# A four-layer spectral network with attention and experts: a new opening stage, weight negation on GpSimd, mode stores on two queues

## What was changed

In the opening, the zeroing of v is gone, and the local product of the first layer reads only the five loaded rows of each half. The image and grid rows of v are sent as ten DMAs by GpSimd at the start. Eight constant tables go to the ScalarE queue, and the first matmuls wait only for the four tables that they read. The first transform works on halves of 64 partitions, and the row tile hat becomes four row tiles of 16 partitions each (at partitions 0, 32, 64 and 96), with its sixteen row copies shared by SyncE and ScalarE and the evictions shared by ScalarE and VectorE. The weights of columns 4 to 11 of the first layer are all issued right after the row copies. The negation of all twelve columns of the first layer, and of eight columns of each later layer, moves from VectorE to GpSimd; VectorE negates the other four of a later layer, now after its share of the last modes. The mode stores of phase_a are issued half by SyncE and half by GpSimd.

```diff
             if l == 0:
-                return [{0: W[:, 0], 1: W[:, 1], 2: spot(XBr, 0, 768), 3: spot(XBr, 768, 768), 4: W[:, 2], 5: W[:, 3],
-                         6: spot(phase, 3072, 768), 7: spot(phase, 3840, 768), 8: spot(phase, 4608, 768),
-                         9: spot(phase, 5376, 768), 10: W[:, 0], 11: W[:, 1]}[ky]]
+                return [W[:, (0, 1, 9, 10).index(ky)] if ky in (0, 1, 9, 10) else
+                        spot(XBr, 768 * (ky == 5), 768) if ky in (2, 5) else
+                        spot(phase, {3: 1536, 4: 2304, 6: 3072, 7: 3840, 8: 4608, 11: 5376}[ky], 768)]
             if ky == 3:
                 return [spot(st, 0, 384), spot(XBr, 1152, 384)]
...
-        xts = phase[0:SY, 4608:6656]
-        hat = phase[0:16, 0:B * M * M]
+        xts = phase[:, 4608:5632]
+        NR = 8 * M * M
         Gy = S[:, 0, 0:384].rearrange("p (r m) -> p r m", r=2)
         Gx = st[0:8 * M, 0:192]
-        fx2, pT, pb, fy1 = S[:, 1, 0:192].rearrange("p (r n) -> p r n", r=2), S[:, 1, 192:320], S[0:16, 1, 320:448], S[0:SY, 1, 448:472]
+        fx2, pT, pb, fy1 = S[:, 1, 0:192].rearrange("p (r n) -> p r n", r=2), S[:, 1, 192:320], S[:, 1, 320:448], S[:, 1, 448:472]
 
...
+        def hat_rows(eng, two):
+
+            for part in range(4):
+                for image in range(2):
+                    r, o = 32 * (2 * image + two) + part, two * 96 + image * 48 + part * M
+                    eng.dma_start(phase[r:r + 1, 0:NR].rearrange("p (n m) -> p n m", m=M), Gx[:, o:o + M]).then_inc(hat_in, 16)
+
         @block.sync
         def _(sp):
             sp.dma_start(xts, xt).then_inc(xt_in, 16)
-            for dst, src in ((fy1, tables[4]), (fx2, tables[5].rearrange("p (r n) -> p r n", r=2)), (pT, pint), (pb, pblk),
-                             (fy[:, :], tables[0]), (fx[:, :], tables[1]), (ix[:, :], tables[2]), (iy[:, :], tables[3]),
-                             (ident[:, :], tables[7]), (avg[:, :], tables[8]), (qs[:, 0:64], qblk), (qbias, qb)):
-                sp.dma_start(dst, src).then_inc(consts, 16)
-            sp.dma_start(hat[4:16].rearrange("p (b n) -> p b n", b=B),
-                         tables[6].unsqueeze(1).broadcast_to([12, B, M * M])).then_inc(hat_in, 16)
+            for dst, src in ((fy1, tables[4]), (fx2, tables[5].rearrange("p (r n) -> p r n", r=2)), (pT, pint), (pb, pblk)):
+                sp.dma_start(dst, src).then_inc(first_in, 16)
             sp.dma_start(lps[:, :], lp[0]).then_inc(lp_loaded, 16)
+            for r in range(4):
+                sp.dma_start(phase[32 * r + 4:32 * r + 16, 0:NR].rearrange("p (b n) -> p b n", b=8),
+                             tables[6].unsqueeze(1).broadcast_to([12, 8, M * M])).then_inc(hat_in, 16)
             sp.wait_ge(primed, 4)
 
...
             def first():
-                weights(0, range(6))
+                weights(0, range(4))
 
                 sp.wait_ge(xxe_done, 1)
-                for part in range(4):
-                    for two in range(2):
-                        for image in range(2):
-                            b0 = image * NJ + two * 8
-                            o = two * 96 + image * 48 + part * M
-                            sp.dma_start(hat[part:part + 1, b0 * M * M:(b0 + 8) * M * M].rearrange("p (n m) -> p n m", m=M),
-                                         Gx[:, o:o + M]).then_inc(hat_in, 16)
-
-                weights(0, (8, 9))
-
-                sp.wait_ge(x0_done, 9)
-                weights(0, (6, 7))
-
-                sp.wait_ge(mix_done, 2)
-                weights(0, (10, 11))
+                hat_rows(sp, 0)
+                weights(0, range(4, M))
 
...
-                            for h in range(4 if i < G // 2 - 1 else 2):
+                            for h in range(2):
...
-            pool.memset(v[:, 0:G * NPOS // 4], 0.0).then_inc(v_zero, 1)
+            for half in range(2):
+                for row in range(5):
+                    src = x.rearrange("(g q) n -> q g n", q=Q)[2 * half + row] if row < 2 else grid[row - 2]
+                    pool.dma_start(v[64 * half + row:64 * half + row + 1, :].rearrange("p (g n) -> p g n", g=G),
+                                   src.unsqueeze(0)).then_inc(v_in, 16)
             pool.memset(Yr[:, :], 0.0).then_inc(zeroed, 1)
...
+            def negate(l, kys):
+                for ky in kys:
+                    slots = wslots(l, ky)
+                    pool.wait_ge(w_loaded[ky], 16 * (l + 1) if ky != 3 else 32 * l + 16)
+                    for a in slots:
+                        for h in range(2):
+                            wi = a[64 * h + 32:64 * h + 64, :, 0:32]
+                            neg = pool.tensor_scalar(wi, wi, -1.0, None, ALU.mult)
+                    neg.then_inc(w_neg, 1)
+                pool.wait_ge(w_neg, M + 8 * l)
+
             def phase_a(a):
-
-                pool.wait_ge(f2e_done, (a + 1) * 2 * (G - 1))
-                for q in range(Q):
-                    for h in range(2, 4):
-                        pool.dma_start(X[32 * h:32 * h + 32, (G - 2) * Q + q], F2o[1][32 * q:32 * q + 32, 0, h]).then_inc(x_pool, 16)
-
+                negate(a + 1, (0, 1, 2, 3, 8, 9, 10, 11))
+                for i in range(G // 2):
+                    for gs in ((2 * i, 2 * i + 1),) if i < G // 2 - 1 else ((2 * i,),):
+                        pool.wait_ge(f2e_done, a * 2 * (G - 1) + 2 * gs[-1] + 2)
+                        for q in range(Q):
+                            for h in range(2, 4):
+                                b, n = gs[0] * Q + q, len(gs)
+                                pool.dma_start(X[32 * h:32 * h + 32, b:b + Q * (n - 1) + 1:Q].rearrange("p b k m -> p b (k m)"),
+                                               F2o[i % 2][32 * q:32 * q + 32, 0:n, h].rearrange("p s k m -> p s (k m)")
+                                               ).then_inc(x_pool[i % 2], 16)
+
+            negate(0, range(M))
...
-            pe.wait_ge(consts, 16 * NCONST)
+            pe.wait_ge(first_in, 64)
...
-                for p in range(NJ):
-                    mm = pe.matmul(ps[:, 0, KR * p:KR * p + KR], xts[:, 128 * p:128 * p + 128], fy1, start=True, stop=True)
+                for p in range(NJ // 2):
+                    for odd in range(2):
+                        rows = slice(64 * odd, 64 * odd + 64)
+                        mm = pe.matmul(ps[:, odd, KR * p:KR * p + KR], xts[rows, 128 * p:128 * p + 128], fy1[rows], start=True, stop=True)
                 mm.then_inc(xy_done, 1)
 
                 pe.wait_ge(lp_loaded, 16)
                 pe.matmul(ps[:, 2, 0:128], pT, wblk, start=True, stop=True).then_inc(fold_done, 1)
                 pe.wait_ge(xye_done, 1)
+                pe.wait_ge(xyd_done, 1)
                 for two in range(2):
                     for ri in range(2):
-                        mm = pe.matmul(ps[0:96, 1, 192 * two:192 * two + 96], Gy[:, ri, 96 * two:96 * two + 96], fx2[:, ri],
+                        mm = pe.matmul(ps[0:96, 3, 192 * two:192 * two + 96], Gy[:, ri, 96 * two:96 * two + 96], fx2[:, ri],
                                        start=ri == 0, stop=ri == 1)
                 mm.then_inc(xx_done, 1)
-                pe.wait_ge(hat_in, 17 * 16)
-                for c in range(9):
-                    if c >= 5:
-                        pe.wait_ge(x0e_done, c - 4)
-                    pe.matmul(ps[:, 3 + c % 5, :], pb, hat[:, 512 * c:512 * c + 512], start=True, stop=True).then_inc(x0_done, 1)
                 pe.wait_ge(folded, 1)
-                pe.wait_ge(x0e_done, 9)
+                pe.wait_ge(hat_in, 20 * 16)
+                for j in range(3):
+                    if j == 2:
+                        pe.wait_ge(x0e_done, 2)
+                        pe.wait_ge(x0d_done, 2)
+                    for r in range(4):
+                        rows = slice(32 * r, 32 * r + 16)
+                        pe.matmul(ps[:, 4 * (1 - j % 2) + r, 0:384], pb[rows], phase[rows, 384 * j:384 * j + 384],
+                                  start=True, stop=True).then_inc(x0_done, 1)
+                pe.wait_ge(x0e_done, 6)
+                pe.wait_ge(x0d_done, 6)
+                pe.wait_ge(consts, 16 * NCONST)
...
-                    pe.wait_ge(w_neg, l * M + 2 * p + 2)
+                    if l > 0 and p in (2, 3):
+                        pe.wait_ge(w_neg_late, 4 * (l - 1) + 2 * p - 2)
+                    else:
+                        pe.wait_ge(w_neg, 2 * p + 2 if l == 0 else M + 8 * (l - 1) + 2 * p + (2 if p < 2 else -2))
...
-                            rows = slice(64 * half, 64 * half + 64)
+                            cols = slice(64 * half, 64 * half + 64)
+                            rows = cols if l > 0 else slice(64 * half, 64 * half + 5)
                             o = 64 * (half ^ turned)
-                            pe.matmul(ps[o:o + 64, OP[n % 4], :], wblk[rows, rows], v[rows, g * NPOS + n * 512:g * NPOS + n * 512 + 512],
```

(103 more changed lines are left out.)

## What the kernel has to compute

```python
h = concatenate([x, gx, gy], axis=-1)          # x is (32, 64, 64, 1), gx and gy a fixed grid
v = h @ p_w + p_b                              # 32 channels
v = transpose(v, (0, 3, 1, 2))
for i in range(4):                             # four spectral layers
    x_ft = rfft2(v)
    out1 = einsum('bixy,ioxy->boxy', x_ft[:, :, :12, :12], W1)   # complex weights
    out2 = einsum('bixy,ioxy->boxy', x_ft[:, :, -12:, :12], W2)
    x1 = irfft2(out_ft, s=(64, 64))            # out_ft: zeros but for out1 and out2
    x2 = einsum('bcxy,cd->bdxy', v, w_w[i]) + w_b[i]
    v = batch_norm(x1 + x2)
    if i < 3: v = relu(v)
h = concatenate([einsum('bcxy,cu->bxyu', v, q_w) + q_b, txt], axis=1)
h = h + attention(layernorm(h))
h = h + experts(layernorm(h))                  # shared expert and top 2 of 8
```

## Baseline

| What | Before |
|---|---|
| median of the runs | 1427.85 us |
| profiled execution, its own time | 1424.89 us |
| span of its trace | 1423.1 us |
| PE busy | 1055.8 us (74%) |
| DVE busy | 876.4 us (62%) |
| ACT busy | 723.6 us (51%) |
| POOL busy | 241.7 us (17%) |
| mean granted TensorE clock, share of full | 0.888 |
| weight load of 384 KB into phase, issue to landing | 3.7 us, median of 19 |
| POOL copy L470 | 871 ns mean, 64 times |

### Its profile

One profiled execution on the slowest core, in us unless ns is written; L12 is line 12 of the kernel. 1 busy time (PEld: TensorE's weight loads), 2 busy tenths in 40 slices (PEclk: granted clock), 3 DMA queues, 4 the chain that ended last, 5 costly groups with the idle time before them and its releaser, 6 DMA issues.

```text
span 1423.1 us, 35427 instructions
## 1 busy us (share of the span) xinstructions
PE 1055.8 (74%) x14397; PEld 695.3 (49%) x14397; DVE 876.4 (62%) x1371; ACT 723.6 (51%) x1358; POOL 241.7 (17%) x225
## 2 busy tenths in 40 slices
PE   2079979959979789889699728207994605999997
PEld 2046659846669666579566403005762403233333
DVE  5047889968889878899778833792116497021221
ACT  0036758846758656678566524102223313766663
POOL 2002000111000111000121112072003630123232
PEclk9999989989989999989899879656777756999999
DMA  4110020110021200021200200400000000243332
GB/s 134 31 48 3 2 91 20 39 52 3 2 92 26 82 3 3 2 93 36 72 2 3 58 19 0 191 22 0 0 0 1 0 0 0 72 78 74 72 71 41
DMA packets 47097, 54.65 MB, mean 38 GB/s; under 512 B 20630, under 2 KB 34310, under 8 KB 46470
## 3 DMA queue, kind: packets, MB, share of 16 engines
q1 hardware_dynamic: 45276, 48.57, 12.7%
q10 hardware_dynamic: 918, 3.67, 0.9%
q0 software_dynamic: 768, 0.44, 0.1%
HBM read 44.02 MB, written 1.82 MB: 32 GB/s over the span
## 4 chain that ended last, share of the span: by engine, by line
PE 39%; DVE 24%; issue 17%; POOL 7%; SPq 6%; DMA 4%; ACT 3%; POOLq 0%; DVEq 0%; ACTq 0%
PE ps L734 9%; PE ps L744 6%; PE ps L722 4%; PE ps L710 4%; DVE S L1289 4%; DVE phase L1289 4%; DVE v L1285 4%; SPq L380 3%; DMA phase<-st 3%; PE ps L854 3%; PE ps L857 2%; DVE v L1503 2%; PE ps L689 2%; PE ps L625 2%; POOL v L547 2%
## 5 line engine op out<-in xcount | busy, mean ns | idle before, releaser
L1349 DVE BATCH_NORM_STATS2 st<-v 128x6 f32<-128x512 f32 x256 | 163.6, 682 | 44.4 <-ACT v L1116 44.4
L1116 ACT ACTIVATE v<-ps,sm 128x512 f32<-128x512 f32 x192 | 116.1, 686 | 69.4 <-PE ps L744 69.3
L1259 ACT ACTIVATE v<-ps,XB 128x512 f32<-128x512 f32 x192 | 116.1, 689 | 69.0 <-PE ps L931 69.0
L625 PE MATMUL ps<-ident,v 128*128 128x128 f32 x768 | 126.7, 292 | 19.4 <-DVE v L1285 19.3
L1603 DVE SCALAR_TENSOR_TENSOR v<-ps,Yr,v 128x512 f32<-128x512 f32 x48 | 36.0, 751 | 166.6 <-PE ps L962 141.2
L734 PE MATMUL ps<-v,lps 64*64 64x512 f32 x1024 | 125.1, 604 | 1.9 <-ACT v L1116 1.9
L470 POOL COPY XB<-phase 128x512 f32<-128x512 f32 (+1 forms) x64 | 53.7, 871 | 342.1 <-DVE phase L1325 181.1
L744 PEld LDWEIGHTS ps<-iy,S 64*128 64x128 f16 x3072 | 85.9, 94 | 49.0 <-DVE S L1330 48.7
L931 PE MATMUL ps<-v 128*128 (+1 forms) x432 | 104.5, 383 | 0.5 <-DVE v L1549 0.5
L744 PE MATMUL ps<-iy,S 64*128 64x128 f16 x3072 | 96.9, 217 | 0.0
L625 PEld LDWEIGHTS ps<-ident,v 128*128 128x128 f32 x768 | 85.8, 146 | 22.7 <-DVE v L1285 22.4
(11 more groups left out here) (251 smaller groups left out, 2348.8 us busy)
## 6 DMA issues: line engine op xcount, KB each, us to landing
v<-masks SPq DMA_DIRECT2D x24, 512.0 KB, 8.1
phase<-in_fw SPq DMA_DIRECT2D x19, 384.0 KB, 3.7
W<-in_fw SPq DMA_DIRECT2D x18, 384.0 KB, 6.3
v<-norms SPq DMA_DIRECT2D x2, 3072.0 KB, 12.5
Xr<-Yr SPq DMA_DIRECT2D x96, 36.0 KB, 1.9
phase<-in_fw ACTq DMA_DIRECT2D x6, 384.0 KB, 4.4
Xr<-XB SPq DMA_DIRECT2D x48, 36.0 KB, 1.9
W<-in_w SPq DMA_DIRECT2D x2, 576.0 KB, 6.9
```

Of the source, the lines that this page charges most:

```text
L625: mm = pe.transpose(ps[:, TP[n % 4], 128 * j:128 * j + 128], src, ident[:, :])
L1116: act.activation(v[:, o:o + 512], ps[:, OP[c % 4], :], ACT.Identity, bias=bw if l > 0 else wb).then_inc(oe_done, 1)
L1259: act.activation(hid[:, e, 512 * fh:512 * fh + 512], ps[:, m % 4, :], ACT.Gelu, bias=B1[:, m:m + 1], scale=1.0 / WS).then_inc(gelu_done, 1)
L1349: dve.bn_stats(st[:, (g * 8 + c) * 6:(g * 8 + c) * 6 + 6], v[:, o:o + 512]).then_inc(bs_done, 1)
```

## Expected

The prediction took waits, not work, to bound the opening and the start of mix in later layers: 1428 - 48 (opening) - 18 (three later layers) = 1362 us, range 1342 to 1390 us.

## Measured

Faster: a run takes 2.5% less time than it did.

The changed kernel takes 1392.42 us (median, 1386.51 to 1396.85) against 1427.25 us for the kernel before in the same comparison. The ratio is 0.9752, with a 95% interval of 0.971 to 0.9794. It is faster by 34.8 us, where 66 us were forecast. The profiled execution took 1386.51 us with a span of 1384.6 us, against 1424.89 and 1423.1 us before.

A forecast was written before the change was run, and what follows sets the result against it.

The forecast's parts named there:

- the later layers: In each of three later layers, mix starts about 3 us earlier and shrinks by about 5 us; net 6 us each, 18 us.
- The opening: Before phase_b's local products of the first layer: they start near 55 to 62 us instead of 109.6 us, gaining say 48 us.
- the modes expanded by about 35 us: In the opening, image rows sent from the start and row copies on two queues let the expansion finish by about 35 us.
- the light load of the old form: In the opening of the kernel before, the image rows' queue moved 1.21 MB at only 12.9% of the engines.
- The strongest way to the other side: Ten image-row DMAs each crawl through one engine, v arrives after about 140 us, phase_b starts 30 us later: 1440 us; slower 0.04.
- The price of a negation on GpSimd: In the opening, 24 GpSimd instructions at an estimated 0.8 us each take about 19 us beside the weight loads.
- The slowing of VectorE by GpSimd: In each later layer, GpSimd's negations beside phase_a may slow VectorE by about 2 us.

## Review

### Why the prediction was wrong

The prediction was 1362 us (1342 to 1390); measured were 1392.4 us. The direction and the size of the later layers were right. The opening was not: it was to gain 48 us and gained 24.1 us.

**The main cause: the image rows of v hold the DMA engines wherever they are sent, and the change sends them beside the first tables and weights.** The prediction read that in the kernel before the last row copy landed 41 us after its issue because the image rows were in flight beside it. The runs fit that reading, though the rows were never taken out of the kernel before: its last row packet ended at 70.1 us and the last copy landed at 71.4 us, and in the changed kernel without the rows the sixteen copies landed 7.4 us after the first issue. The step that failed is the next one: "the image rows are sent from the start, and the row copies go out on two queues, so I expect the modes expanded by about 35 us". It took the rows for something that is out of the way once it is early. In fact they are in flight until 46 us, and the pblk table that the first matmul needs landed at 24.9 us, the lps table at 37.2 us and the first weight at 51.7 us; the modes were expanded at 65 us. With the row DMAs left out the first matmul started at 6.7 us and the kernel took 1354.3 us: the rows cost 38 us of the changed kernel, more than the 30 us by which the prediction missed.

The trace of the kernel before already had a price for this beside the row copy. Two weight loads that were issued when the rows were in flight landed after 41.3 us, where the earlier ones took 5.9 us (DMA view, 0 to 60 us: issues, KB each, median us to landing):

```profile
W<-in_fw SPq DMA_DIRECT2D x4, 384.0 KB, 5.9
...
phase<-in_fw SPq DMA_DIRECT2D x2, 384.0 KB, 41.3
```

**More than half of it comes from the form in which the rows are sent.** The change turned four DMAs into ten, each written to one partition. The four had held 93 us of DMA engine time in the kernel before, the ten held 365 us, for the same 1.31 MB; the prediction took the light load of the old form (12.9% of the engines) and did not ask what the new form would hold. With the same ten DMAs spread over eight partitions each they held 148 us, a packet of 16 KB took 1.76 us instead of 4.04 us, and the kernel took 1370.6 us. That the single partition does it is likely but not separated from the size of the packets, since the spread DMAs had no packets of 8 KB. What the old four DMAs would cost if they were sent first was not run. With the same rows on ScalarE's queue it took 1386.3 us and with the first weights held back behind the row copies 1393.8 us, so neither the queue nor the early weights are the cause. The Trainium skill has a mechanism for this on its page "SBUF — State Buffer", section "Door 1: The DMA port swizzle": four neighbouring partitions share one of sixteen DMA ports, of some 27 GB/s each. By that page eight of the ten rows lie on two ports, and an estimate from its figures is 524 KB / 27 GB/s = 19 us for each. The runs agree in direction, since the spread DMAs were faster; that the ports are the mechanism no run here shows, and the rows took 42 us (3.9 to 46.3 us), more than twice that estimate.

**The strongest way to the other side named the right transfers and the wrong harm.** It had the ten row DMAs crawl, each through one engine, and v arrive at 140 us. The rows did crawl, but they had landed by 46 us, and the local products, which need v, started at 85.5 us behind mix, so v was not what they waited for. The harm was done to the other transfers, which the prediction did not price.

**The price of a negation on GpSimd was too low.** It was put at 0.8 us, from a copy of 1.1 us over four times the partitions. Measured were 1.17 us in the opening and 1.28 us on the mean of one group over all layers. The copy took 1.09 us, so the smaller tile did not take less; its operand also skips every other run of 32 elements, and why it takes so long was not tried. The 24 negations of the first layer took 29.6 us (51.75 to 81.36 us) instead of 19 us. GpSimd made no pause in them, so the end of mix was set by the landing of the first weight plus these 29.6 us. Even without the rows the last matmuls of mix waited for them, until 42.7 us.

**The later layers were sized well.** The prediction had 18 us; the marks of the two traces give 17.4 us, and with the kernel before and this part of the change alone the marks give 16.3 us and the whole time 12.5 us. Mix starts earlier because the last modes are no longer behind negations, and it is 3.9 us shorter in layer two. The slowing of VectorE by GpSimd, put at 2 us a layer, shows only in part: its 96 activation instructions were busy for 82.3 us instead of 78.5 us in the three layers, with a slightly smaller median (801 against 815 ns) and a longer tail (at most 1106 against 868 ns), while the multiplications behind them (L1289 before, L1326 after) took 172.2 us instead of 176.1 us. Why these got shorter stays open.

**A term that was missing: the clock.** The first layer's inverse stage, from its first local product to the aggregation, took 90.4 us instead of 86.5 us. TensorE's granted clock was 0.51 from 90 to 95 us and 0.66 from 165 to 170 us, that is in the first stretch nearly all and in the second in part the lower of its two levels (1.2 GHz), where it had been 1.00 in all of this stage before:

```profile
90.00:95.00 5.00, 5.00 (x66) 4.61 (x66) 2.22 (x4) 2.65 (x5) 0.00 (x0) 0.51 0.01 3
...
165.00:170.00 5.00, 5.00 (x72) 3.66 (x68) 3.96 (x7) 3.56 (x7) 0.00 (x0) 0.66 0.01 3
```

These two stretches of the kernel after show, in order, the busy time of TensorE, its weight loads, VectorE, ScalarE and GpSimd, then the granted clock. TensorE was busy without a gap in both. From 80 to 84 us the clock had been 0.66 once already, and in the 5 us before that TensorE had been busy for 1.6 us. But the kernel before had such stretches too (0.4 of 3 us from 104 us) and kept 1.00. The same stage took 86.5 us without the rows, 87.8 us with the rows on ScalarE's queue and 90.5 us with the weights held back, the last two at mean clocks of 0.98 and 0.94. So about 4 us of what the rows cost are here. What decides the clock stays open.

The sum of the two traces: 24.1 us to the first local product, less 3.9 us in the first inverse stage, 17.4 us in the later layers and 0.9 us behind them make 38.5 us, the difference of the spans.

### What to carry to other kernels

A transfer that is issued early is not out of the way: before moving one to the start, look in the trace for what else landed late while it was in flight, and price it by the time that its packets hold the engines, not by its bytes (the same 1.31 MB held 93, 148 or 365 us here). Long rows written into single partitions by DMAs of their own were the dearest form tried; where the layout allows, spread the bytes over partitions, or keep them away from the small transfers on which the first instructions wait. When work moves to a slower engine that had been idle, look for the last instruction of its series, since it becomes the wait of the stage.

### What the runs showed of the hardware

- Packets of 16 KB that DMAs wrote to single partitions took 4.04 us each on the mean, and 1.76 us when the same data were written over eight partitions each; while the first kind was in flight a table of 65.5 KB landed after 34.1 us instead of 4.1 us.
- The same 1.31 MB held 365 us of DMA engine time as ten DMAs (128 packets of 8 and 16 KB) and 93 us as four (44 packets of 16 and 64 KB), and was in flight for about 41 us in both forms.
- Issue also slows down. With the rows on ScalarE's queue, SyncE needed 12.5 us to issue eight row copies, against 5.4 us without rows; ScalarE issued its eight in 5.1 us in both.
- A GpSimd multiplication of 32 partitions by 384 elements took 1.17 us, where VectorE took 0.35 us for the same (medians), and a GpSimd copy of 128 partitions by 512 elements took 1.09 us on the mean. (The 871 ns of the table before are a mean over copies of 512 and of 256 elements, 1.11 and 0.63 us.) The smaller tile took longer.
- Matmuls that read 5 rows took as long as those that read 64 (587 against 588 ns, the shortest of each).
